# v's variance from sums of products over pixels, with a second, pixels-first copy of x, in an eight-core Hough and wavelet kernel

### What is the reference?

```python
y   = conv1x1(x, W_to)                                   # 128 -> 32 channels, 8 images of 32x32
ht  = einsum('bcp,pq->bcq', relu(y), vote) / total       # Hough vote
z   = relu(batchnorm(conv_rho(ht, W_filt)))
iht = einsum('bcq,pq->bcp', z, vote) / W                 # back to pixels
h2  = conv3x3(concat([y, iht]), W_cat) + b_cat           # 32 channels
yy  = conv1x1(h2, W_from) + b_from                       # 128 channels
v   = x + yy
v   = (v - mean(v)) / sqrt(var(v) + 1e-5)                # mean, var over batch and pixels, per channel
# then, per image: Haar transform, 1x1 fusion, spatial gate, channel gate, 1x1 projection, inverse Haar
```

### What was edited?

The variance of v is no longer taken from v. x's own statistics are taken by VectorE from 16 half images (`x_stats`). The rest follows from sums over pixels of h2 times x and of h2 times h2, as 32 x 128 and 32 x 32 matrices: VectorE transposes `h2` in blocks of 32 (`hT`), and TensorE multiplies it with itself and with a second copy of x that lies with pixels on the partitions (`xh`, a new input of 4 MB, loaded in four planes). Two small products with `wfrom` and a product with a constant give the variance. Only the core's own image is projected and added. Of the 17 pieces, 11 are loaded ahead of the tail and 6 (`LATE`) behind `gram_x_ps`; nine looks are made ahead of the tail and the others inside and behind it.

```diff
-ACT_LOOKS = (0, 1, 2, 3, 4, 5, 6)
-DVE_LOOKS = ((7, 8), (9, 10), (11, 12), (13, 14), (15, 16))
+BEHIND_ZT, BY_ONE, LATE = 6, 9, 11
+ACT_LOOKS = (0, 1, 2, 3, 4, 5, 6, 7, 8, 9, 10, 11, 14, 15, 16)
+DVE_LOOKS = ((12, 13),)
+ACT_FIRST, ACT_BACK, ACT_SOON = 2, 4, 9
...
+X_EARLY = (2, 1, 1, 1)
+X_BACK = 7
...
@@ SyncE
+            load_xt(range(NXB // 2))
+            sp.wait_ge(sem("rT_ps"), 2 * G)
+            load_piece(EARLY)
+            sp.wait_ge(sem("zaff"), 1)
+            load_xt(range(NXB // 2, NXB))
+            for i in range(EARLY + 1, BEHIND_ZT):
                 load_piece(i)
+            sp.wait_ge(sem("zt"), G * NCH)
+            for i in range(BEHIND_ZT, BY_ONE):
                 load_piece(i)
+            for i in range(BY_ONE, LATE):
+                wait_piece(sp, i - 1)
+                load_piece(i)
+            sp.wait_ge(sem("gram_x_ps"), 1)
+            for i in range(LATE, NPIECE):
                 load_piece(i)
@@ TensorE, tail
-                project_from(0) ... project_from(3), add_x(0) ... add_x(2), warm(WARM_V)
+                def project_own():
+                    for q in range(G):
+                        mm = nc.tensor.matmul(bank[q][:, :], wfrom[CW * q:CW * q + CW, :], h2[CW * q:CW * q + CW, OWN, :],
+                                              start=True, stop=True, tile_position=(CW * q, 0), skip_group_check=True)
+                    mm.then_inc(sem("own_ps"), 1)
+                def gram(j, of, planes, c0, first=False, last=False):
+                    for n in range(NPT):
+                        t = n % 4
+                        mm = nc.tensor.matmul(bank[of][CW * t:CW * t + CW, c0:c0 + CW * (planes[1] - planes[0])],
+                                              hT(j)[:, n, :], xh[:, planes[0]:planes[1], j, n, :],
+                                              start=(first and n < 4), stop=(last and n >= NPT - 4),
+                                              tile_position=(0, CW * t), skip_group_check=True)
+                    return mm
+                project_own()
+                gram(1, GRAM_FIRST_BANK, (0, NXB + 1), 0, first=True)
+                gram(0, GRAM_FIRST_BANK, (0, NXB + 1), 0)
+                gram(3, GRAM_FIRST_BANK, (NXB, NXB + 1), C)
+                gram(2, GRAM_FIRST_BANK, (NXB, NXB + 1), C, last=True).then_inc(sem("gram_h_ps"), 1)
+                nc.tensor.matmul(bank[V_BANK][:, 0:J], wfrom[:, :], hsum[:, :], start=True, stop=True).then_inc(sem("vlin_ps"), 1)
+                gram(3, GRAM_LAST_BANK, (0, NXB), 0, first=True)
+                nc.tensor.matmul(bank[GRAM_LAST_BANK][0:CW, 0:C], gram_half[:, :], wfrom[:, :], start=False, stop=False,
+                                 tile_position=(0, 0), skip_group_check=True)
+                gram(2, GRAM_LAST_BANK, (0, NXB), 0, last=True).then_inc(sem("gram_x_ps"), 1)
...
+                    mm = nc.tensor.matmul(bank[V_BANK][:, 8:9], prod[:, n, :], two_nth[:, :], start=(n == 0), stop=(n == 1))
@@ ScalarE
+            look_at_pieces(ACT_BACK)
             act.wait_ge(sem("iht_ps"), 3)
             iht_to_pad(2, "iht_sb")
+            look_at_pieces(ACT_SOON - ACT_FIRST - ACT_BACK)
             def tail(run):
+                for j in range(J):
+                    nc.scalar.activation(h2[:, j, :], bank[4 + j][:, :], ACT.Identity, accum_out=hsum[:, j:j + 1])
+                    look_at_pieces(1)
+                nc.scalar.activation(gram_half[:, :], bank[GRAM_FIRST_BANK][:, C:C + CW], ACT.Copy, scale=0.5)
                 nc.scalar.activation(wh[:, :], ...)
-                (the six squares of V_SUMMED and one of V_SQUARED)
+                    look_at_pieces(1)      # ahead of vvar_ok; another ahead of gate_ps, another behind chm, two behind the bands
@@ VectorE
+            def x_stats(count):
+                for _ in range(count):
+                    V.bn_stats(xst[:, n, :], X[:, b, 512 * h:512 * h + 512]).then_inc(sem("x_stats"), 1)
+            x_stats(X_EARLY[0])            # ahead of ht4_lo(4)
+            x_stats(X_EARLY[1])            # behind z_stats(3)
+            x_stats(X_EARLY[2])            # between z_stats(6) and z_stats(7)
+            x_stats(X_EARLY[3])            # ahead of zagg 2
+            x_stats(X_BACK)                # in the place of four sums of X; the last 4 behind iht_to_pad_dve(3)
             def tail(run):
+                for n, j in enumerate((1, 0, 3, 2)):
+                    V.transpose(hT(j).rearrange("p n c -> p (n c)"), bank[4 + j][:, :]).then_inc(sem("hT"), 1)
+                for h in range(2):
+                    v = X[:, OWN, 512 * h:512 * h + 512]
+                    V.scalar_tensor_tensor(v, bank[h][:, :], small[:, 25:26], v, ALU.add, ALU.add).then_inc(sem("v_sb"), 1)
+                times_w(0, GRAM_FIRST_BANK)
+                times_w(1, GRAM_LAST_BANK)
+                V.tensor_scalar(small[:, 13:14], bank[V_BANK][:, 8:9], small[:, 34:35], 0.0, ALU.add, ALU.max)  # vvar_ok
...
                 if run == 0:
+                    look_at_pairs()        # pieces 12 and 13, behind max_sb, ahead of spat
```

More of the change, by code:

```diff
@@ L176 @@
         "lifted": 2, "mix": 8, "res_top": 2, "res_bottom": 2}
[L181 to L190, removed]
+GRAM_FIRST_BANK, GRAM_LAST_BANK, V_BANK, WARM_BANK, PROJ_BANK = 2, 3, 5, 6, 7
+X_HALVES = 2 * B
+X_EARLY = (2, 1, 1, 1)
+X_BACK = 7
 def due(name, n, run):
@@ L197 @@
 NQT = 4
+NPT = 512 // CW
+NXB = C // CW
 HP = HH // 2
@@ L248, in hough_haar_program @@
         ring = at("ring", [128, NVOTE], F32R, r_votes)
+        xh = at("xh", [128, NXB + 1, J, NPT, CW], F32, r_raw)
+        r_h2 = r_raw + 4 * (NXB + 1) * J * NPT * CW
+        assert 4 * NXB * J * NPT * CW <= r_tiles - r_raw and 4 * NXB // 2 * J * NPT * CW <= 4 * NVOTE and r_h2 >= r_tiles
         tiles = at("tiles", [128, NTILE], F32R, r_tiles)
@@ L263, in hough_haar_program @@
         pieces = [*early]
-        pieces += [at(f"piece_raw{n}", [128, PIECE], F32, r_raw + 4 * PIECE * n) for n in range(RAW_SLOTS)]
         pieces += [at("piece_r_sb", [128, PIECE], F32, r_rest)]
-        pieces += [at(f"piece_votes{n}", [128, PIECE], F32, r_votes + 4 * PIECE * n) for n in range(VOTE_SLOTS)]
         pieces += [at("piece_rtot", [128, PIECE], F32, r_rtot)]
         pieces += [at(f"piece_z{n}", [128, PIECE], F32, r_z + 4 * PIECE * n) for n in range(Z_SLOTS)]
[L269 to L273, removed]
+        assert len(pieces) == max(SLOTS) + 1 and Z_SLOTS * PIECE <= B * NCH * 128
+        h2 = at("h2", [128, J, 512], F32, r_h2)
+        prod = at("prod", [128, 2, C], F32, r_h2 + 4 * J * 512)
+        gram_half = at("gram_half", [128, CW], F32, r_h2 + 4 * J * 512 + 4 * 2 * C)
+        assert r_h2 + 4 * (J * 512 + 2 * C + CW) <= r_tiles + 4 * NTILE
         wto = new("wto", [128, CW])
@@ L426, in halve_v @@
             ops.tensor_scalar(x_halves[:, :, :], x_halves[:, :, :], 0.5, None, ALU.mult).then_inc(sem("v_halves"), 1)
[L428 to L437, removed]
+        hT = lambda j: xh[:, NXB, j, :, :]
         block = ctx.enter_context(nc.Block())
@@ L473, in _, with load_xt @@
             sp.dma_start(w2t[:, :], ins["w2_t"]).then_inc(sem("l1_in"), 16)
+            def load_xt(planes):
+                for n in planes:
+                    sp.dma_start(xh[:, n, :, :, :], ins["xt"][:, n]).then_inc(sem("xt_in"), 16)
             sp.wait_ge(sem("votes_r"), 2 * NCH)
@@ L727, in _ @@
                     pe.wait_ge(sem("z_sb"), J + 1)
+                    pe.wait_ge(sem("vec_in"), 16)
+                    nc.tensor.matmul(bank[ZAGG_BANK][:, 2:3], wfrom[0:CW, :], vec[0:CW, V_BCAT:V_BCAT + 1], start=True, stop=True,
+                                     tile_position=(0, 0)).then_inc(sem("vconst_ps"), 1)
                 nc.tensor.matmul(bank[ZAGG_BANK][:, n:n + 1], same_ch[:, :], small[:, n:n + 1], start=True, stop=True) \
@@ L783, in tail @@
                 warm = lambda n: keep_clock(n, bank[o][:, :], rT[:, 0, 0, 0, :], rT[:, 0, 0:2, :, :].rearrange("p k g m -> p (k g m)"))
[L785 to L806, removed]
@@ L808, in tail @@
-                pe.wait_ge(sem("h2_act"), due("h2_act", 1, run))
[L809 to L818, removed]
@@ new lines, in tail @@
+                pe.wait_ge(sem("gram_half"), due("gram_half", 1, run))
+                nc.tensor.matmul(bank[GRAM_LAST_BANK][0:CW, 0:C], gram_half[:, :], wfrom[:, :], start=False, stop=False,
+                                 tile_position=(0, 0), skip_group_check=True)
+                gram(2, GRAM_LAST_BANK, (0, NXB), 0, last=True).then_inc(sem("gram_x_ps"), 1)
+                o = WARM_BANK
+                for n in range(2):
+                    pe.wait_ge(sem("prod"), due("prod", n + 1, run))
+                    if n == 0:
+                        pe.wait_ge(sem("vshift"), due("vshift", 1, run))
+                    mm = nc.tensor.matmul(bank[V_BANK][:, 8:9], prod[:, n, :], two_nth[:, :], start=(n == 0), stop=(n == 1))
@@ L872, in tail @@
                 sums_of(1)
[L873 to L877, removed]
```

(112 more changed lines are left out.)

161 lines of the change are left out of this document (51 added, 110 removed).

### What did one profiled run look like?

One profiled execution on the slowest core, in us unless ns is written; L12 is line 12 of the kernel. 1 busy time (PEld: TensorE's weight loads), 2 busy tenths in 40 slices (PEclk: granted clock), 3 DMA queues, 4 the chain that ended last, 5 costly groups with the idle time before them and its releaser, 6 DMA issues.

```text
span 110.8 us, 2680 instructions; the slowest of 8 cores (109.2 to 110.8 us)
## 1 busy us (share of the span) xinstructions
PE 99.6 (90%) x1097; PEld 69.0 (62%) x1097; DVE 74.3 (67%) x157; ACT 58.3 (53%) x111; POOL 20.4 (18%) x54
## 2 busy tenths in 40 slices
PE   6998978998999999999989999999999979996900
PEld 4412357885769979954479998576725438885600
DVE  0005559996957925846599998999859896633691
ACT  0022076745265005556599489999076898721110
POOL 7600000000600000059600091000006930000000
PEclk9999999999999999999999999999999999999596
DMA  1899999999999999982079999930000000000005
GB/s 21 163 322 271 302 321 298 344 347 333 311 360 314 293 327 350 346 299 83 4 232 237 293 318 321 387 129 6 0 6 0 0 0 0 0 0 0 6 9 192
DMA packets 6655, 20.90 MB, mean 189 GB/s; under 512 B 1128, under 2 KB 1520, under 8 KB 6384
## 3 DMA queue, kind: packets, MB, share of 16 engines
q1 hardware_dynamic: 6064, 17.45, 49.5%
q0 software_dynamic: 432, 3.12, 8.8%
q10 hardware_dynamic: 144, 0.13, 0.3%
HBM read 20.17 MB, written 0.52 MB: 187 GB/s over the span
## 4 chain that ended last, share of the span: by engine, by line
PE 66%; DVE 10%; DMA 10%; ACT 5%; SPq 4%; issue 2%; DVEq 0%
PE psum L663 13%; PE psum L748 12%; PE psum L651 12%; DMA raw<-votec 10%; PE psum L605 9%; PE psum L900 3%; PE psum L583 3%; PE psum L790 2%; DVE X L1429 2%; PE psum L850 2%; PE psum L616 2%; PE psum L574 2%; PE psum L628 1%; PE psum L868 1%; SPq L445 1%
## 5 line engine op out<-in xcount | busy, mean ns | idle before, releaser
L651 PE MATMUL psum<-ht,w_rho_r 128*128 128x360 f32 (+1 forms) x72 | 13.4, 337 | 0.5 <-ACT ht L963 0.5
L651 PEld LDWEIGHTS psum<-ht,w_rho_r 128*128 128x128 f32 x72 | 11.9, 188 | 2.7 <-issue 1.4
L748 PE MATMUL psum<-tiles,zT 128*128 128x288 f32 (+9 forms) x84 | 13.0, 314 | 0.4 <-ACT zT L963 0.4
L748 PEld LDWEIGHTS psum<-tiles,zT 128*128 128x128 f32 x84 | 12.0, 189 | 2.0 <-ACT zT L963 1.3
L605 PE MATMUL psum<-ring,rT 128*128 128x160 f32 (+7 forms) x96 | 11.9, 278 | 0.3 <-ACT rT L963 0.3
L605 PEld LDWEIGHTS psum<-ring,rT 128*128 128x128 f32 x96 | 11.1, 191 | 0.6 <-ACT rT L963 0.5
L663 PE MATMUL psum<-pad_i,w 32*32 32x512 f32 x288 | 10.3, 596 | 0.0
L663 PE MATMUL psum<-pad,w 32*32 32x512 f32 x288 | 10.3, 598 | 0.0
L574 PE MATMUL psum<-X,wto 128*32 128x512 f32 x32 | 8.3, 597 | 0.5 <-DMA X<-x 0.5
L963 ACT ACTIVATE ring<-raw 128x650 fp32r<-128x650 f32 (+5 forms) x6 | 5.0, 826 | 6.9 <-DMA raw<-votec 6.7
L663 PEld LDWEIGHTS psum<-pad_i,w 32*32 32x32 f32 x288 | 6.7, 103 | 2.9
(11 more groups left out here) (193 smaller groups left out, 179.8 us busy)
## 6 DMA issues: line engine op xcount, KB each, us to landing
X<-x SPq DMA_DIRECT2D x7, 512.0 KB, 14.6
early_piece<-rest SPq DMA_DIRECT2D x4, 512.0 KB, 13.2
piece_raw<-rest SPq DMA_DIRECT2D x4, 512.0 KB, 11.9
piece_votes<-rest SPq DMA_DIRECT2D x4, 512.0 KB, 7.8
piece_z<-rest SPq DMA_DIRECT2D x3, 512.0 KB, 9.8
tiles<-votet POOLq DMA_DIRECT2D x1, 1084.0 KB, 13.5
tiles<-votet POOLq DMA_DIRECT2D x1, 1082.0 KB, 16.9
tiles<-votet POOLq DMA_DIRECT2D x1, 880.0 KB, 9.8
```

The lines of the kernel that those rows point to most:

```text
L651: mm = nc.tensor.matmul(o[:, :, c0:c0 + CSEG + pads], w_rho_r[:, wl, s, :], ht4[:, hl, b, :, CZ - CSEG - pads:CZ], start=(first and s == 0 ...
L748: return nc.tensor.matmul(bank[NR * g + r][:, :].rearrange("p (y x) -> p y x", x=WW)[:, y0:y1, x0:x1], zT[:, g, c, l, w, :, :].rearrange(" ...
```

### What were the times without the change?

| before | |
|---|---|
| time, median of 3 | 112.74 us (112.57 to 112.82) |
| span of the profiled execution, core 7 | 110.8 us (cores 109.2 to 110.8) |
| TensorE busy | 99.6 us (90%) |
| VectorE busy | 74.3 us (67%) |
| ScalarE busy | 58.3 us (53%) |
| DMA | 20.90 MB, 189 GB/s over the span |
| chain of waits by engine | PE 66%, DVE 10%, DMA 10%, ACT 5% |

### Faster or slower?

The edit cost 2.9% of the run time.

The changed kernel takes 116.0 us (median of 6 runs, 115.34 to 116.38) against 112.78 us before: a ratio of 1.0287, 95% interval 1.0254 to 1.0321. It is slower by 2.9%, where 110.6 us was forecast.

What follows compares the result with a forecast made beforehand. The prediction put the stretch from h2 to the variance on the path: 3.1 us gained there, less 0.3 for slip and 0.7 for the late pair, net 2.1 us, giving 110.6 us, 8 times in 10 between 109.0 and 112.3.

Steps and rivals of the forecast that it cites:

- The new variance: From h2 to the variance: one TensorE chain replaces engines taking turns, variance near 89.9 us, 3.1 us earlier.
- The narrow products: In the sums of products behind h2: the 32 narrow ones are bound by issue, 0.036 us an instruction, 2.3 us.
- The wide ones: In the sums of products behind h2: 64 products of 160 or 128 columns cost about 4.3 us by columns.
- The first eviction and the core's own projection: Start of the stretch from 80.94 us: first h2 eviction ends near 81.8, the core's own projection near 82.3.
- from the last product to the variance: Behind the sums' end near 89.0: product with wfrom, last product and addition add 0.9 us.
- The allowance of 0.3 us for the early statistics of x: VectorE's early statistics, some 0.6 us each, go into gaps of 0.91 us and less between z statistics; 0.3 us slip.
- The last looks and the flag fit beside the bands and the last store: In the tail: final looks at loaded pieces and their flag fit beside other work, with no cost in the sum.
- The pieces 12 and 13 are there near 95.8, which costs 0.7 us: Before the gates: VectorE's look at this late pair ends near 97.0, but the gates need VectorE at 96.3; 0.7 us lost.
- The rate of 320 GB/s: Six late pieces from 89.0 us: 1.64 us a piece at this rate, estimated 2 us ahead of the first byte.
- Loads ahead of the tail still end near 79: Loads ahead of the tail grow by two pieces, 3.3 us, and still end near 79 us.
- The way to the other side that the prediction named, 113.5 us,: Narrow products don't overlap and late pieces stall VectorE and ScalarE in the gates 2 us more; slower had chance 0.11.

### Why was the prediction wrong?

The changed kernel took 116.0 us against 112.8 before, and the prediction said 110.6. The main cause is the looks at the late pieces, in two places. The flag that gathers them comes when the result is nearly done, and the kernel ends 4.9 us behind it, because TensorE then loads the flag and sits 3.9 us in its branch over the slow path: with the flag alone put back ahead of the gates the changed kernel took 113.3 us, 2.7 less, and the kernel before with nothing but a late flag took 115.3 us, 2.4 to 2.5 more. And VectorE's look at pieces 12 and 13 stands in front of the gated map and waits for its load: moved behind the map it took 112.4 us, 3.6 less. With both edits the kernel took 110.8 us, 1.8% faster than before, but its early flag counts the looks at nine of the 17 pieces alone, so this is a measure of the two costs and no finished kernel. "Slowest core" below is the slowest of the profiled execution.

- **The new variance came out right in the sum, not in its terms.** The prediction gave 9.0 us from h2's first eviction to the variance (80.94 to 89.9); the slowest core took 9.2 (81.47 to 90.70), where the kernel before took 12.1. The terms were off and made up for each other. The narrow products were priced at 2.3 us, 0.036 us an instruction, a figure read from products of 512 columns in the convolution; they took 0.7 us. The wide ones took 4.6 us where 4.3 was forecast. The first eviction and the core's own projection took 1.9 us instead of 1.4, and from the last product to the variance it took 1.95 us instead of 0.9, 0.9 of it because VectorE was still at small sums of its own when the last product ended at 88.75. That the sum came out was luck in part.
- **The allowance of 0.3 us for the early statistics of x was not needed.** The step from the last z statistics to the scale and shift of z took 5.29 us (48.02 to 53.31) with one of them inside, and 5.29 us (48.28 to 53.57) without.
- **"The last looks and the flag fit beside the bands and the last store" is the step that failed.** The looks fit, the flag doesn't: it stood at 108.43 in the slowest core, 0.02 us before the last store was issued, and the prediction priced what follows a flag at nothing. It is 4.89 us in the mean of eight cores. In the slowest core the load of the flag took 0.76 us of it and TensorE's branch 3.9 us (109.30 to 113.20); ScalarE's and VectorE's branches took 0.05 and 0.08 us. Before, the flag was there ahead of the gates, and TensorE's branch, 3.25 to 3.83 us in the eight cores, was over by 104.8 to 106.4 us, under the bands and their evictions. In the kernel before with nothing but a late flag it took 4.1 us in the slowest core and ended 0.3 us before the end. The Trainium skill, page "Runtime: NRT & Kernel Launch", section "Instruction fetch mechanics", says that a taken branch to a target outside the two pages of instructions that an engine holds must first fetch that page by DMA. The trace agrees as far as it goes: one packet of 16 KB on an instruction queue lies within TensorE's branch and took 1.2 us. It doesn't show what fills the other 2.7 us of the branch; that stays open.
- **"The pieces 12 and 13 are there near 95.8, which costs 0.7 us" was mis-sized.** Their loads began when forecast (88.8 against 89.0), but they were there at 98.0 in the slowest core, and the gated map began 2.4 us behind the gates. The rate of 320 GB/s was that of a long stream, and the prediction gave it to every core alike. In the changed kernel core 3 loaded first, at 401 to 426 GB/s, and lost 0.2 us; core 2 began 2 us later and got 229 to 338 GB/s while core 3 was still loading. That the time goes by the core that is served last is an inference from this.
- **A slower clock behind the wait wasn't in the sum, but it isn't what made the slowest core slower.** With the flag alone put back ahead of the gates, the four cores that waited 2.7 to 3.2 us for the pair all did the bands in 3.78 us at a granted clock of 0.50, and the four that didn't wait took 1.99 to 2.52. But the kernel before, without any such wait, shows 2.91 to 3.51 us in four of its cores, and its slowest core took 3.51 us where that of the changed kernel took 3.37.
- **"Loads ahead of the tail still end near 79" held in the earliest core alone, and was beside the point.** They ended between 79.2 and 82.5 us over the eight cores, at 82.5 in the slowest, and nothing of the result waited for the last of them. The piece that mattered landed at 70.96, and ScalarE's copy of the product back to pixels stood behind its look until 72.04. With two looks moved behind the copy the kernel still took 116.0 us, since VectorE then waited for the pair up to 3.4 us; with the other two edits made as well, it took 110.6 against 110.8 us, a difference that these runs can't tell from none.
- **The way to the other side that the prediction named, 113.5 us,** had half of it: the late pieces stall the gates by 1.7 us more than forecast (2.4 instead of 0.7), where it said 2. The narrow products did overlap. The flag was in neither story.

### What carries over to other kernels?

Work that is off the path for its data can be on it for its order: an in-order engine that waits for a load it doesn't need now holds up what it has in hand, so such a look belongs where the engine is idle anyway and the load has long landed. A value on which control flow hangs has a latency of its own, here 4.9 us from the value to the end, and must be early enough for it, even if the slow path is never entered. And a transfer that every core starts in the same phase is better priced for the core that is served last than by the rate of a long stream. A forecast that comes out should still be checked term by term: here two terms were off by a factor of two and three in opposite directions.

### What did the runs show of the hardware?

**Two neighbouring cores and what they load.** The windows of the changed kernel, core 2 and then core 3 (columns as above):

```profile
90.00:92.00 2.00, 1.92 (x13) 1.51 (x14) 1.06 (x5) 1.25 (x2) 1.30 (x1) 1.00 0.46 111
92.00:94.00 2.00, 2.00 (x19) 1.96 (x19) 1.17 (x6) 1.48 (x4) 0.00 (x0) 1.00 1.02 338
94.00:96.00 2.00, 1.85 (x15) 1.66 (x14) 0.83 (x3) 1.41 (x4) 0.00 (x0) 1.00 0.96 229
```

```profile
90.00:92.00 2.00, 2.00 (x20) 1.96 (x18) 1.13 (x4) 1.29 (x4) 0.00 (x0) 1.00 1.04 426
92.00:94.00 2.00, 1.85 (x14) 1.66 (x14) 1.03 (x3) 1.58 (x5) 0.00 (x0) 1.00 1.03 401
94.00:96.00 2.00, 1.53 (x11) 0.95 (x9) 1.55 (x5) 0.67 (x3) 0.00 (x0) 1.00 0.98 287
```

In the run with the early flag the waiting cores were 1, 3, 4 and 6, and the others 0, 2, 5 and 7: one of each pair 0-1, 2-3, 4-5, 6-7. It isn't always so: in the changed kernel cores 4 to 7 all waited, 1.6 to 2.6 us. The times of different cores are each from its own start, so the windows may be shifted against each other. The Trainium skill, page "Trainium Architecture — The Big Picture", section "The hierarchy (trn2)", says that two cores share one stack of HBM, and "DMA: Bandwidth & Descriptors", section "Specifications", gives about 358 GB/s for a core as half of 716. By the windows, one core took 426 GB/s when its neighbour took 111, and the two together 739 and 516 GB/s. That agrees with a limit that the two share, and 358 is then what each gets when both load, not a bound of one core. That the sharing makes the late core late is an inference from these patterns; no run here took the neighbour's load away.

**A flag's date shows in the end even when the block behind it is not entered**: flag to end was 4.66 to 5.07 us in the changed kernel and 4.70 to 5.44 us in the kernel before with a late flag.

**One engine's branch is long, the others' are not.** TensorE's branch over the slow path took 3.25 to 3.83 us in the kernel before, 3.67 to 4.02 in the changed kernel and 3.79 to 4.45 in the kernel before with a late flag; ScalarE's and VectorE's took 0.05 and 0.08 us in each. In the kernel before it began 8.4 us before the end of the slowest core, and the end waited for the last store instead. Why TensorE's is the long one no run here shows.
